# Layer 1's attention: statistics and normalisations by single tiles, placed behind the subtractions

### What does this kernel compute?

```python
def _layernorm(x, axis=-1, eps=1e-05):
    m = jnp.mean(x, axis=axis, keepdims=True)
    v = jnp.var(x, axis=axis, keepdims=True)
    return (x - m) / jnp.sqrt(v + eps)
...
x = x + jnp.tanh(g_xattn[0]) * L0_xattn(ctx_768, _layernorm(x), ...)
x = x + jnp.tanh(g_ffn[0]) * L0_ffn(_layernorm(x), ...)         # 64 experts
x = x + jnp.tanh(g_xattn[1]) * L1_xattn(_layernorm(x), ctx_768, ...)
x = x + jnp.tanh(g_ffn[1]) * L1_ffn(_layernorm(x), ...)         # 8-bit quantised
# L1_xattn: 16 heads of 64, softmax(q @ k.T * scale) @ v, then Wo and bo
# L1_ffn quantises its input by max(abs(x)) over the whole tensor
```

### What does the change do?

`stats`, `norm`, `last_stats` and `last_norm` now stand for one tile each instead of a group of four, and a new function `between` puts them into a step at three places: behind the first `rest`, behind the second and behind the third. Group 1's statistics are taken in the experts instead of in step 0. The early statistics of tiles 28 to 30 fall away as an entry of their own.

```diff
-                if g == 7 and c in (8, 12, 16, 20):
-                    EXPERTS.append(("stats1",) if c == 8 else ("norm", 8) if c == 12 else ("turn", 8, c // 4 - 4))
+                if g == 7 and c in (8, 12, 16, 20, 24):
+                    EXPERTS.append(("stats1", c // 24) if c in (8, 24) else ("norm", 8) if c == 12 else ("turn", 8, c // 4 - 4))
...
+    def between(i, z):
+        g, t = divmod(i, 4)
+        o = []
+        if z == 0:
+            if 0 <= i - 5 < 31:
+                o.append(("last_stats", i - 5))
+            o += [("last_norm", j) for j in (range(i - 9, i - 8) if 9 <= i < 33 else range(2 * i - 42, 2 * i - 40) if 33 <= i < 35 else ())]
+            if i >= 13 and t == 1 or i == 35:
+                o.append(("peak", (i - 13) // 4 if i < 35 else 6))
+        elif t in (1, 2) and g < 6:
+            o.append(("stats", 4 * g + 8 + 2 * (t - 1) + z - 1))
+        elif t == 3 and g < 6:
+            o.append(("norm", 4 * g + 8 + z - 1))
+        elif t == 0 and g < 7:
+            o += [("norm", 4 * g + 4 + n) for n in ((2 * z - 2, 2 * z - 1) if i == 0 else (z + 1,))]
+        return o
+
     for i in range(NT + 4):
...
-        if g < 7 and t < 2:
-            ATTEND.append((("stats", "norm")[t], g + 1))
-        if i >= 8 and t in (0, 2, 3):
-            ATTEND.append((("last_stats", None, "last_norm", "peak")[t], g - 2))
...
         if 2 <= i < NT + 2:
             ATTEND += [("flip", i - 2, 1), ("rest", i - 2, 0)]
+        ATTEND += between(i, 0)
...
             ATTEND += [("flip", i - 2, 2), ("rest", i - 2, 1)]
+        ATTEND += between(i, 1)
...
             ATTEND.append(("rest", i - 2, 2))
+        ATTEND += between(i, 2)
...
-    ATTEND += [("last_stats", 7), ("last_norm", 7), ("peak", 7)]
-    ATTEND.insert(ATTEND.index(("gather", NT - 1)), ("early_stats", 7))
+    ATTEND += [("last_stats", 31)] + [("last_norm", j) for j in range(28, 32)] + [("peak", 7)]
...
+        def stats_tile(i, done):
+
+            if aggregated:
+                W.after(aggregated[-1])
+            W.after(W.own(e.bn_stats(st6[:, i % 4, :], xs[:, i, :])))
+            aggregated.append(W.own(e.bn_aggr(mv[:, i, :], st6[:, i % 4, :])))
+            if i % 4 == 3:
+                W.after(aggregated[-1])
+                ts(rst[:, i - 3:i + 1], mv[:, i - 3:i + 1, 1], EPS, None, ALU.add).then_inc(S[done], 1)
+
+        def normed_tile(dst, i, done):
+            ts(dst[:, i % 4, :], xs[:, i, :], mv[:, i, 0:1], rst[:, i:i + 1], ALU.subtract, ALU.mult).then_inc(S[done], 1)
```

More of the change, by code:

```diff
@@ L463, in emit @@
     assert at == len(SIDE)
-    ATTEND += [("last_stats", 7), ("last_norm", 7), ("peak", 7)]
-    ATTEND.insert(ATTEND.index(("gather", NT - 1)), ("early_stats", 7))
+    ATTEND += [("last_stats", 31)] + [("last_norm", j) for j in range(28, 32)] + [("peak", 7)]
+    for what, n0 in (("stats", 8), ("norm", 4), ("last_stats", 0), ("last_norm", 0), ("peak", 0)):
+        assert [x[1] for x in ATTEND if x[0] == what] == list(range(n0, 8 if what == "peak" else 32)), what
     POOLED = [n for n in range(46) if n % 6 in (1, 4)]
@@ L1031, in stats @@
             m.then_inc(S[done], 1)
+        aggregated = []
+        def stats_tile(i, done):
[8 more added lines that the diff above has]
+            ts(dst[:, i % 4, :], xs[:, i, :], mv[:, i, 0:1], rst[:, i:i + 1], ALU.subtract, ALU.mult).then_inc(S[done], 1)
         def normed(dst, g, done="xn"):
             for i in range(4 * g, 4 * g + 4):
-                ts(dst[:, i % 4, :], xs[:, i, :], mv[:, i, 0:1], rst[:, i:i + 1], ALU.subtract,
-                   ALU.mult).then_inc(S[done], 1)
+                normed_tile(dst, i, done)
         def turned_lo(XTh_, XTl_, k, bk, n):
@@ L1504, in vector @@
             elif x[0] == "stats1":
-                W.wait_ge("my", DONE[0] + 2)
-                stats(0)
+                W.wait_ge("my", DONE[x[1]] + 2)
+                stats(x[1])
             elif x[0] == "widen":
@@ L1563, in vector @@
             elif x[0] == "stats":
-                W.wait_ge("my", DONE[x[1]] + 2)
-                stats(x[1])
+                W.wait_ge("my", DONE[x[1] // 4] + 2)
+                stats_tile(x[1], "var")
             elif x[0] == "norm":
-                g = x[1]
+                g = x[1] // 4
                 W.wait_ge("rstd", 16 + g + 1)
                 W.wait_ge("xT", 2 * (22 + g))
[L1570 to L1577, removed]
+                normed_tile(mxh, x[1], "xn")
             elif x[0] == "last_stats":
-                W.wait_ge("x2", 4 * x[1] + 4)
-                stats(x[1], "fvar", first=3 if x[1] == 7 else 0)
+                W.wait_ge("x2", x[1] + 1)
+                stats_tile(x[1], "fvar")
             elif x[0] == "last_norm":
-                g = x[1]
+                g = x[1] // 4
                 W.wait_ge("frstd", g + 1)
@@ L1585, in vector @@
                     W.wait_ge("wt", 11)
-                normed(XH[g], g, "fxn")
+                normed_tile(XH[g], x[1], "fxn")
             elif x[0] == "peak":
@@ L2094, in gpsimd @@
         rstd(0, 16, "var", "rstd")
+        rstd(1, 17, "var", "rstd")
         for x in ATTEND:
@@ L2098, in gpsimd @@
                 e.memset(sw, 1.0).then_inc(S["const"], 1)
[L2099 to L2102, removed]
+            elif x[0] == "stats" and x[1] % 4 == 3:
+                rstd(x[1] // 4, 16 + x[1] // 4, "var", "rstd")
+            elif x[0] == "last_stats" and x[1] % 4 == 3:
+                rstd(x[1] // 4, x[1] // 4, "fvar", "frstd")
             elif x[0] == "gather":
```

### What did one profiled run look like?

How to read it: one execution, slowest core, us unless ns; L and a number is a source line. 1 busy time by engine, 2 the same in 40 slices (tenths; PEclk the granted TensorE clock), 3 DMA queues, 4 the chain that set the end, 5 groups by cost and what they waited for, 6 DMA issues and landing times.

```text
span 2277.1 us, 39221 instructions
## 1 busy us (share of the span) xinstructions
PE 2033.6 (89%) x14917; PEld 1256.3 (55%) x14922; DVE 1672.2 (73%) x2787; ACT 1239.7 (54%) x2916; POOL 666.2 (29%) x520
## 2 busy tenths in 40 slices
PE   7797888888876799999989999999999988799796
PEld 3454555556544444444456666666666656577643
DVE  5887576675878799956157777777778767676688
ACT  2456867868655466555533333333333366677585
POOL 0306768667665624000000000000000013244463
PEclk7898999998987899999999999999999999899997
DMA  4241000000000357454586666666666660000002
GB/s 125 62 114 52 2 1 2 1 1 3 20 20 1 103 215 263 198 222 177 197 244 193 204 192 196 205 190 197 205 188 198 204 207 1 1 1 1 1 1 74
DMA packets 134331, 255.34 MB, mean 112 GB/s; under 512 B 17868, under 2 KB 62785, under 8 KB 134017
## 3 DMA queue, kind: packets, MB, share of 16 engines
q1 hardware_dynamic: 113616, 185.05, 27.1%
q10 hardware_dynamic: 20529, 67.79, 7.5%
HBM read 169.28 MB, written 82.44 MB: 111 GB/s over the span
## 4 chain that ended last, share of the span: by engine, by line
PE 58%; DVE 23%; ACT 12%; issue 4%; DMA 2%; POOL 1%; SPq 1%; ACTq 0%; DVEq 0%; POOLq 0%
PE ps L483 55%; DVE arena L1005 8%; DVE arena L1014 7%; ACT arena L1956 5%; DVE arena L1008 4%; PE ps L491 3%; ACT arena L1705 3%; DVE arena L1021 2%; DVE arena L1011 1%; ACT arena L1964 1%; SPq L2151 1%; ACT arena L1806 1%; DMA arena<-share_scratch 1%; DMA arena<-in_Wk 1%; DVE arena L1024 0%
## 5 line engine op out<-in xcount | busy, mean ns | idle before, releaser
L483 PE MATMUL ps<-arena 128*128 128x512 f16 (+11 forms) x13703 | 1904.7, 297 | 128.6 <-ACT arena L1705 43.0
L483 PEld LDWEIGHTS ps<-arena 128*128 128x128 f16 (+6 forms) x13708 | 1113.6, 102 | 837.3 <-issue 114.9
L1005 DVE TENSOR_TENSOR arena<-arena 128x512 f32<-128x512 f32 (+6 forms) x991 | 721.8, 762 | 141.2 <-ACT arena L1914 92.4
L1705 ACT ACTIVATE arena<-ps,arena 128x512 f32<-128x512 f32 (+3 forms) x512 | 342.1, 686 | 196.9 <-PE ps L483 165.9
L1005 DVE TENSOR_TENSOR arena<-ps,arena 128x512 f16<-128x512 f32 (+9 forms) x440 | 238.1, 567 | 247.0 <-ACT arena L1709 105.7
L2021 POOL TENSOR_TENSOR arena<-arena 128x4 f32<-128x4 f32 (+3 forms) x50 | 84.2, 1684 | 1101.7 <-DVE arena L1008 1100.7
L1914 ACT CAST arena<-arena 128x512 f16<-128x512 f32 x256 | 158.2, 618 | 435.2 <-DVE arena L1005 429.9
L2060 POOL TENSOR_TENSOR arena<-arena 128x512 f16<-128x512 f32 (+1 forms) x288 | 345.9, 1222 | 99.6 <-ACT arena L1705 98.2
L1705 ACT ACTIVATE arena<-ps 128x512 f16<-128x512 f32 (+1 forms) x512 | 273.9, 605 | 72.8 <-PE ps L483 68.8
L491 PE MATMUL ps<-arena 128*128 128x128 f32 (+3 forms) x1214 | 197.8, 293 | 110.0 <-DVE arena L1014 36.4
L1011 DVE SCALAR_TENSOR_TENSOR arena<-ps,arena 128x512 f32<-128x512 f32 (+5 forms) x270 | 185.3, 689 | 116.2 <-PE ps L483 77.8
(11 more groups left out here) (82 smaller groups left out, 452.9 us busy)
## 6 DMA issues: line engine op xcount, KB each, us to landing
wide_scratch<-arena ACTq DMA_DIRECT2D x128, 512.0 KB, 2.6
arena<-share_scratch SPq DMA_DIRECT2D x512, 128.0 KB, 3.8
arena<-wide_scratch SPq DMA_DIRECT2D x128, 512.0 KB, 4.8
mq_scratch<-arena SPq DMA_DIRECT2D x16, 308.0 KB
vw_scratch<-arena SPq DMA_DIRECT2D x32, 154.0 KB
arena<-mq_scratch SPq DMA_DIRECT2D x16, 308.0 KB, 5.6
arena<-vw_scratch SPq DMA_DIRECT2D x8, 576.0 KB, 6.4
arena<-in_x SPq DMA_DIRECT2D x4, 1024.0 KB, 9.4
```

Of the source, the lines that this page charges most:

```text
L483: return e.matmul(o, l, r, start=start, stop=stop, skip_group_check=True)
L1005: return e.tensor_tensor(o, a, b, op)
L1705: return e.activation(o, i, f, bias=bias, scale=scale)
```

### What were the times without the change?

| | us |
|---|---|
| median of 3 runs | 2281.51 (2277.84 to 2286.36) |
| profiled execution, its own time | 2279.03 |
| profiled execution, span | 2277.1 |
| TensorE busy | 2033.6 (89%) |
| VectorE busy | 1672.2 (73%) |
| ScalarE busy | 1239.7 (54%) |
| GpSimd busy | 666.2 (29%) |

### What was expected?

TensorE was taken as nearest its limit, with gaps opened by VectorE's order; half of a 39 us ceiling, 5 us in three side groups and 1.2 us in four others, gave about 20 us gained: 2261 us, range 2243 to 2277.

### Faster or slower?

Run time stayed within half a per cent, down by 0.37%.

| | before | changed |
|---|---|---|
| median of 5 runs, us | 2282.65 (2277.84 to 2286.36) | 2274.20 (2273.28 to 2276.74) |
| ratio to before | 1 | 0.9963, 95% interval 0.9950 to 0.9976 |
| profiled span, us | 2277.1 | 2273.7 |
| first exponential of the attention to its last gather, us | 308.4 | 300.0 |

The kernel is faster by about 8.4 us, and the attention alone shortens by 8.4 us between the two traces. (In the trace of the changed kernel the attention starts 3.7 us later; 3.0 us of that is there at 1773 us, ahead of every changed instruction.)

What follows compares the result with a forecast made beforehand.

Steps and rivals of the forecast that it cites:

- Behind the subtractions, where VectorE now sits idle for ScalarE: Layer 1's attention: blocks cut into tiles go behind the subtractions, into VectorE's idle time; the work itself hardly changes.
- TensorE as the limit: Layer 1's attention: TensorE is the engine nearest its limit, 31.93 us busy of 34.20 in the clean group.
- the floor: TensorE's least time per group at full clock: 31.93 us plus about 2 us for the side flips.
- the ceiling: Most the attention could gain: roughly 10 us in each of three side groups, 2 us per clean one, near 39 us.
- Side groups, 5 us each in three: Attention groups with woven-in side work: about half of the ceiling gained, 5 us in each of three.
- the rounds and handshakes: Side groups: the side work's own rounds and its TensorE-ScalarE handshakes stay, so only about half of the ceiling is taken.
- Clean groups, 1.2 us in each of four: The four other attention groups: 1.2 us gained in each, from a ceiling of 2 us in each clean one.
- A tile's statistics alone cost a tenth of a microsecond more, off the path: VectorE in the attention: single-tile statistics cost 0.43 + 0.18 us plus small gaps, a tenth or so more than batched.
- Group 1's statistics hide in the experts: Group 1's statistics move into the experts, where TensorE was the limit, so they should hide.
- The tail keeps its order: The end after the last gather keeps its order: statistics of tile 31, four norms, peak.
- The way to the other side: Pieces between first subtraction and third maximum delay that maximum, some 0.5 us in 32 tiles: 2297 us; slower: 0.07.

### Why was the prediction right in direction and wrong in size?

The forecast was 2261 us (2243 to 2277), 20 us gained; the time was 2274.2 us, 8.4 us gained. The time lies inside the range; the sum is more than twice too large. Side groups are here the three groups of steps 4 to 15, into which work on the feed-forward's weights is woven; clean groups are the four from step 16 on.

The main cause of the outcome is a chain on which ScalarE and VectorE wait for each other in turn. Taking the statistics blocks from between the first and the second maximum shortened the first step of a group by 2.3 us in clean groups (steps 16, 20 and 24) and by 3.3 and 2.3 us in steps 8 and 12. In steps 16 to 23 all of it was paid back in the group's other steps (2.6 us in steps 17 to 19), because the single tiles were put onto the same chain: ScalarE's waits behind the third subtractions of a group grew by 1.9 us in all, and a wait of 0.8 us for the maximum behind the peak came in. Two kernels show both halves: with the statistics put back in that place, tile by tile, the time was 2286.0 us, 11.8 us more than the changed kernel's; with the pieces behind the third subtraction moved behind the second, and nothing else, it was 2267.4 us, 6.8 us less.

- **"Behind the subtractions, where VectorE now sits idle for ScalarE": the step that failed.** In its sum the prediction gave the pieces no cost in their new places. But behind a step's third subtraction comes the next tile's first maximum, and it is ScalarE that stands idle there: a norm tile of 0.3 us lengthened such a step by 0.3 us (7.34 to 7.66), and a tile's statistics lengthened ScalarE's wait by 0.54 and 0.75 us. Ahead of the second and third exponentials of a step, single tiles alone gave ScalarE no wait in steps 16 to 23; together with the peak they gave 0.8 us.
- **TensorE as the limit: wrong in the clean groups of steps 16 to 23.** The prediction took TensorE's busy time (31.93 of 34.20 us in a clean group) for the floor and its idle time for the ceiling, and called TensorE the engine nearest its limit. The chain that ended last holds no TensorE work in steps 16 to 23, in either kernel. TensorE waited there for the others; its idle time was a symptom and did not say where the pieces could go. With the statistics put back in blocks, steps 16 to 19 took 36.69 us at a granted clock of 1.00 and steps 20 to 23 took 36.70 us at 0.95, so that a slower TensorE cost nothing there. In steps 8 to 15 it is otherwise: TensorE's work is 25% of that chain before the change and 64% after it.
- **Side groups, 5 us each in three: mis-sized.** Measured: -0.8, 3.3 and 3.9 us, 6.4 instead of 15. The floor of some 34 us at full clock was not in reach: TensorE stayed busy for 35.96 and 36.21 us in steps 8 to 11 and 12 to 15, at granted clocks of 0.92 and 0.96. The groups also hold the side work's own VectorE time, which the change left in place: with seven roundings of weights cut from 1.11 us (one from 2.06 us) to 0.60 us, some 4.5 us of VectorE's time, the three groups fell by 6.6 us together, in two of them at a higher granted clock; where the clock was nearly the same (steps 8 to 11), 1.5 us spared gave 1.9 us. The prediction named the rounds and handshakes as what stays, and still took half of the gap to a clean group.
- **What the side groups did gain: in part not told apart.** Of the 7.2 us that steps 8 to 15 gained, 3.5 us went again with the statistics put back in blocks and 0.9 us with the normalisations of `last_norm` put back, both at the changed kernel's granted clocks of 0.92 and 0.96. The rest was not taken apart: the norm blocks of the next group left too, and the clock in these steps was 0.89 and 0.92 before the change.
- **Clean groups, 1.2 us in each of four: mis-sized.** Measured: -0.3, -0.2, 1.4 and -0.2 us, 0.6 instead of 4.8. With the pieces behind the third subtraction moved behind the second, steps 16 to 23 gained 1.0 us per group over the kernel before: nearly the forecast, but by an order that the change does not have.
- **A tile's statistics alone cost a tenth of a microsecond more, off the path: both too kind.** It was 0.18 us more, and in a group's second and third steps on the path.
- **Group 1's statistics hide in the experts: nearly.** The attention started 0.7 us later by them (3.7 us later between the two traces, of which 3.0 us were there ahead of every changed instruction), and its first four steps gained 1.3 us.
- **The tail keeps its order: right.** From the reciprocal of step 31 to the last gather both kernels took 17.38 us.
- **The way to the other side, the third maximum delayed in every tile:** in steps 16 to 23 it was so in the steps with a peak, where ScalarE waited 0.8 us for it, and not in the others. Moving the peak behind the second subtraction of a group's fourth step took 0.7 us from one step and put 1.1 us on another.

Putting only the normalisations of `last_norm` back into blocks cost 3.8 us (2278.0 us). In steps 8 to 15 that was 0.9 us. In steps 16 to 23 it was 1.2 us per group, but the block took 3.22 us there, against 1.28 us in the clean groups of the kernel before; where it took 1.28 us again (steps 24 to 31), a group was 0.4 us shorter than with single tiles. That these blocks weighed in the clean groups of the kernel before is thus not shown.

### What carries over to other kernels?

When two engines hand work to each other in a ring, look in the chain of work that ended last for the place where the *other* engine stands idle: a piece put there costs its full time, however small, and the idle time of a third engine does not show that place, even where that engine is the busiest (TensorE, 32 of 34 us in a clean group). Pieces that are moved are gained only if the new place is one where their own engine waits; here the last subtraction of a step to the next tile's first maximum was not such a place. Splitting a batch has a price per piece (0.18 us per tile of statistics here), which is free only off the chain.

### What did the hardware show that was not expected?

A norm of four tiles and GpSimd's scaling do not run side by side at full speed: in 12 of the 13 cases of the kernel before one of them gives way, in the other one both do (3.22 and 2.92 us). In the side groups otherwise the block took 3.22 us beside a scaling of 2.26 us; in the clean groups the block took 1.28 us and the scaling 3.23 us (timelines of VectorE and GpSimd, kernel before):

```profile
1936.78 2.26 POOL L2113 TENSOR_TENSOR arena<-arena 128x1232 f32<-128x1232 f32 x1 [3.12 <-DVE arena L1601]
...
2046.55 1.28 DVE L1008 TENSOR_SCALAR arena<-arena 128x256 f32<-128x256 f32 x4
...
2046.71 3.23 POOL L2113 TENSOR_TENSOR arena<-arena 128x1232 f32<-128x1232 f32 x1 [0.99 <-DVE arena L1601]
```

In the changed kernel no norm tile runs beside a scaling, but for one that starts in the last 0.1 us of one, and all 32 scalings take 2.25 us (groups of the page, before, then changed):

```profile
L2113 POOL TENSOR_TENSOR arena<-arena 128x1232 f32<-128x1232 f32 x32 | 79.5, 2486 | 78.5 <-DVE arena L1601 78.5
```

```profile
L2141 POOL TENSOR_TENSOR arena<-arena 128x1232 f32<-128x1232 f32 x32 | 71.9, 2246 | 100.0 <-DVE arena L1628 100.0
```

The Trainium skill, SBUF — State Buffer, section "Who interferes with whom", says that VectorE's tensor_scalar in a mode that uses two ports and GpSimd share a pair of ports, and that the one that comes second waits for the whole of the other's instruction. The trace agrees in the sizes: the scaling grew by 3.23 - 2.25 = 0.98 us, less than the block's 1.28 us, and the block grew by 1.94 us, less than the scaling's 2.26 us. In both cases the block started 0.16 us ahead of the scaling (1936.62 and 1936.78; 2046.55 and 2046.71), so what decided who gave way is not settled by these rows.
